# Normalized tiles parked in attention buffers, weight loads and first projections moved ahead of attention

## The diff under test

Normalized tiles 4 to 11 move from `Wo` to four pairs of slices of `OFM`, two slices of `Pb`, and `Qs` and `Ks`, which are all unused until the first attention. `Wo` is loaded by one DMA in the first stage, and no longer in eight pieces during and after the first attention; `Wv`'s first half is requested right behind `W3`, and its second half when the first V products are done. The first half of V is computed at the end of the first stage, and at tile 26 for the second segment; the first query and key projections go ahead of `down` of tile 3, and to tile 26. The query/key weights of the second segment's first two head pairs are loaded at tiles 19 and 21, its V weights at tile 23 and no longer at tile 21.

```diff
 def attention_steps(seg, fill):
 
-    yield ("q", seg, 0)
-    yield ("k", seg, 0)
-    for kc in range(NQ):
-        yield ("v", seg, 0, kc)
     for hp in range(8):
...
         yield ("pnorm", seg, hp, 3)
-        if seg == 0 and hp % 2 == 1:
-            yield ("wo", hp // 2)
...
         yield from after.get(m, ())
+        if m in (54, 55, 56, 57):
+            yield ("v", 0, 0, m - 54)
...
     yield from first_steps()
     for n in range(4):
+        if n == 3:
+            yield ("q", 0, 0)
+            yield ("k", 0, 0)
...
         for n in range(4 * g, 4 * g + 4):
-            if g == 3:
-                yield ("wo", 4 + n % 4)
...
+            if n == 19:
+                yield ("wqk", 8)
             if n == 21:
+                yield ("wqk", 9)
+            if n == 23:
                 yield ("wv", 2)
+            if n == 26:
+                for kc in range(NQ):
+                    yield ("v", 1, 0, kc)
+                yield ("q", 1, 0)
+                yield ("k", 1, 0)
     yield from attention_steps(1, 20)
...
         def xn_at(n):
             if 4 <= n < 12:
-                return Wo[:, n - 4, :].rearrange("p (c t) -> p c t", c=CI)
+                k = n - 4
+                place = (OFM[:, 2 * k:2 * k + 2, :].rearrange("p a t -> p (a t)") if k < 4 else
+                         Pb[:, k - 3].rearrange("p c h k -> p (c h k)") if k < 6 else
+                         (Qs, Ks)[k - 6][:, :, :].rearrange("p a t -> p (a t)"))
+                return place.rearrange("p (c t) -> p c t", c=CI)
             return XN[:, n % 8, :, :]
...
                 gp.dma_start(out=W3[:], in_=dw3.rearrange("b p c -> p b c")).then_inc(d_w3, 16)
+                load_wv(0)
...
                             load_x(k)
+                        if at[0] == BATCH_OF[10]:
+                            gp.dma_start(out=Wo[:], in_=dwo.rearrange("k p c -> p k c")).then_inc(d_wo, 16)
                         if at[0] == BATCH_OF[14]:
                             gp.wait_ge(v_xn, 16)
                             load_wqk(0)
-                            load_wv(0)
                             load_wqk(1)
-                    elif st == "wo":
-                        (k,) = at
-                        if k == 0:
-                            gp.wait_ge(p_gu, max(GU_LAST[n] for n in range(4, 12)) + 1)
-                        gp.dma_start(out=Wo[:, k, :], in_=dwo[k], max_dma_last_dim=2048).then_inc(d_wo, 16)
+                    elif st == "wqk":
+                        load_wqk(*at)
...
-                        if n + NWQK < 16:
+                        if n + NWQK < 16 and n + NWQK not in (8, 9):
                             load_wqk(n + NWQK)
```

More of the change, by code:

```diff
@@ L601, in bank_wait, with wait_attended @@
                             t_.wait_ge(*free[b])
+                def wait_attended(seg):
+                    if seg == 0:
+                        t_.wait_ge(a_tr, TR_NO[("xt", 15)] + 1)
+                    else:
+                        for a in (30, 31):
+                            t_.wait_ge(d_xt[a % 2], 16 * ((a - 16) // 2 + 1))
                 for st, *at in steps():
@@ L661, in _ @@
                             if m in ATT0:
-                                t_.wait_ge(d_wo, 8 * 16)
+                                t_.wait_ge(d_wo, 16)
                                 t_.wait_ge(a_av, 8 if m == 12 else 16)
@@ L680, in _ @@
                         if st == "q" and hp == 0:
[L681 to L685, removed]
+                            wait_attended(seg)
                         t_.wait_ge(d_wqk[n % NWQK], 16 * (n // NWQK + 1))
@@ L698, in _ @@
                         t_.wait_ge(d_wv, 16 * (2 * seg + half + 1))
+                        if half == 0 and kc == 0:
+                            wait_attended(seg)
                         bank_wait(b)
```

## The computation

```python
xn = _layernorm(x)
x  = x + attention(xn) + ffn(xn)

# attention: of every 2048 tokens, each 4th one (512 tokens) attends; 16 heads of 64
qkv    = xi @ w_in.T + b_in
scores = q @ k.T / sqrt(64), causal
out    = softmax(scores) @ v @ w_out.T + b_out       # zero for the other tokens

# ffn: 8 experts of width 128, the best 6 per token, and a shared one of width 256
out_shared = silu(xf @ ws1) * (xf @ ws2) @ ws3
h          = silu(xf @ w1[e]) * (xf @ w2[e])
out_routed = sum over e of gate[e] * (h @ w3[e])
```

## Baseline

| | before |
|---|---|
| time, median of 3 runs | 706.3 us (705.51 to 708.99) |
| profiled execution, its own time | 706.14 us |
| span of its slowest core (core 0) | 704.6 us |
| spans of the 8 cores | 687.9 to 704.6 us |
| TensorE (PE) busy | 607.8 us, 86% of the span |
| VectorE (DVE) busy | 336.0 us, 48% |
| ScalarE (ACT) busy | 250.1 us, 35% |
| chain that ended last, by engine | PE 60%, DMA 16%, DVE 10%, ACT 6%, issue 6% |
| transposes in that chain | PT from hse 5%, HT from hse 4%, PT from hss 4% |
| GpSimd's DMA queue | 69.24 MB, 46.4% of 16 engines' span |
| SyncE's DMA queue | 27.02 MB, 29.8% |

### Profiler output for the unedited kernel

How to read it: one execution, slowest core, us unless ns; L and a number is a source line. 1 busy time by engine, 2 the same in 40 slices (tenths; PEclk the granted TensorE clock), 3 DMA queues, 4 the chain that set the end, 5 groups by cost and what they waited for, 6 DMA issues and landing times.

```text
span 704.6 us, 11750 instructions; the slowest of 8 cores (687.9 to 704.6 us)
## 1 busy us (share of the span) xinstructions
PE 607.8 (86%) x3336; PEld 300.7 (43%) x3336; DVE 336.0 (48%) x940; ACT 250.1 (35%) x627; POOL 94.7 (13%) x143
## 2 busy tenths in 40 slices
PE   1589899998938959378989999999897999779996
PEld 1464554443414424144544445455342444354442
DVE  4655545552433636354554336455436466552311
ACT  2345635420423524233442223433344445431100
POOL 1400000101210201020102310110011110130021
PEclk9999999999988989679999999999999899988999
DMA  8899902779999998981975663899849898751132
GB/s 221 202 195 193 228 11 64 115 133 173 205 145 137 186 128 153 123 160 25 160 134 119 140 159 84 205 191 100 125 77 169 167 191 162 164 109 27 32 104 90
DMA packets 120366, 97.02 MB, mean 138 GB/s; under 512 B 95840, under 2 KB 97904, under 8 KB 120304
## 3 DMA queue, kind: packets, MB, share of 16 engines
q0 software_dynamic: 25456, 69.24, 46.4%
q1 hardware_dynamic: 94848, 27.02, 29.8%
HBM read 79.21 MB, written 16.78 MB: 136 GB/s over the span
## 4 chain that ended last, share of the span: by engine, by line
PE 60%; DMA 16%; DVE 10%; ACT 6%; issue 6%; SPq 1%; DVEq 1%; ACTq 0%; POOLq 0%; POOL 0%
PE PS L623 31%; PE PS L667 12%; DMA PT<-hse 5%; PE PS L690 5%; DMA HT<-hse 4%; PE PS L671 4%; DMA PT<-hss 4%; PE PS L701 4%; DVE nmx L867 2%; DVE bns L754 2%; DMA res<-x 2%; PE PS L738 1%; ACT Pb L949 1%; ACT hse L949 1%; ACT L898 1%
## 5 line engine op out<-in xcount | busy, mean ns | idle before, releaser
L623 PE MATMUL PS<-Wgu,XN 128*128 128x512 bf16 x768 | 173.7, 385 | 2.8 <-DVE hse L837 2.8
L837 DVE SCALAR_TENSOR_TENSOR hse<-sil,gate,PS 128x128 bf16<-128x128 bf16 x256 | 76.4, 344 | 139.0 <-ACT sil L898 125.7
L667 PE MATMUL PS<-W,HT 128*128 128x512 bf16 x560 | 132.5, 386 | 0.2 <-issue 0.2
L898 ACT ACTIVATE sil<-PS 128x256 bf16<-128x256 f32 (+1 forms) x192 | 63.2, 348 | 173.4 <-PE PS L623 155.0
L623 PEld LDWEIGHTS PS<-Wgu,XN 128*128 128x128 bf16 x768 | 75.2, 99 | 93.3 <-issue 10.0
L667 PEld LDWEIGHTS PS<-W,HT 128*128 128x128 bf16 x560 | 54.5, 99 | 63.2 <-issue 4.4
L850 DVE TENSOR_TENSOR res<-PS,res 128x512 f32<-128x512 f32 x64 | 44.0, 689 | 64.8 <-PE PS L671 39.6
L867 DVE TENSOR_REDUCE nmx<-PS 128x2 f32<-128x256 f32 (+1 forms) x64 | 52.2, 815 | 41.9 <-PE PS L720 41.9
L690 PE MATMUL PS<-XN,Wqk 128*128 128x512 bf16 x256 | 64.4, 398 | 0.0
L623 PE MATMUL PS<-Wsh,XN 128*128 128x256 bf16 (+1 forms) x384 | 53.0, 305 | 11.9 <-ACT OFM L959 5.0
L623 PE MATMUL PS<-Wgu,Wo 128*128 128x512 bf16 x256 | 57.9, 379 | 0.0
(11 more groups left out here) (86 smaller groups left out, 584.4 us busy)
## 6 DMA issues: line engine op xcount, KB each, us to landing
res<-x POOLq DMA_DIRECT2D x32, 512.0 KB, 7.2
out<-res POOLq DMA_DIRECT2D x32, 512.0 KB, 4.2
XF<-x POOLq DMA_DIRECT2D x20, 512.0 KB, 5.8
Wqk<-wqk POOLq DMA_DIRECT2D x16, 512.0 KB, 8.3
Wgu<-wgu POOLq DMA_DIRECT2D x4, 1024.0 KB, 21.6
Wv<-wv POOLq DMA_DIRECT2D x4, 1024.0 KB, 11.9
W<-w POOLq DMA_DIRECT2D x1, 2560.0 KB, 50.7
Wqk<-x POOLq DMA_DIRECT2D x4, 512.0 KB, 15.7
```

Source lines behind the costliest of these rows:

```text
L623: ins = t_.matmul(PS[:, b, 0:nk], xn[:, ci, :], w[:, ci, k0:k0 + nk], start=(ci == 0), stop=(ci == CI - 1))
L667: ins = t_.matmul(PS[:, h, :], ht[:, k, :], W3[:, k, cols], start=(k == 0), stop=(k == NB - 1 and not 0 <= attended < 4))
L837: ins = v.scalar_tensor_tensor(h[:, 128 * k:128 * (k + 1)], s[:, 128 * k:128 * (k + 1)], gate[:, n % 16, e:e + 1], PS[:, b, 256 + 128 * k: ...
L898: s.activation(out=sil[:, i % 4, 0:nk], in_=PS[:, b, 0:nk], func=AF.Silu).then_inc(a_sil, 1)
```

## A guess before measuring

The prediction took TensorE to set the pace in the first attention, except for three waits for transposed probabilities. From 706.3 us it took 31 there and 1 in the second attention, giving 674 us, range 663 to 690.

## Measured

The edit saved 3.3% of the run time.

The kernel became faster: four runs took 683.07 to 709.97 us, median 690.11, and the ratio to the time before is 0.9667, with a 95% interval from 0.9621 to 0.9713. The ratio leaves out runs in which some cores took longer at a lower granted clock, the median does not, and the profiles of two of the experiments (output weights in pieces again, and query and key weights cut) are of runs that it would leave out. So the change is worth 3.3%, or 23.5 us of the 707.0 us that the kernel before took over its four runs.

A forecast was written before the change was run, and what follows sets the result against it.

The forecast's parts named there:

- second and third stop of TensorE: First attention, before probability-times-V products: 7.68 and 9.69 us, transposes late behind output-weight pieces issued at 242.05 and 275.30 us.
- the first stop: First attention, before a probability-times-V product: 12.80 us behind the second V-weight half, to go with an earlier request.
- the 30.2 us of the three stops: First attention: TensorE's three waits for transposed probabilities, 12.80, 7.68 and 9.69 us, nearly all expected to go.
- the way to the other side: Residual, output and query/key transfers also delay transposes: waits stay about 30 us, tile 26 stalls 7; 713 us; slower 0.04.
- 31 us from the first attention: Expected gain there: nearly all of the 30.2 us of waits and most of 5 us of slow matmuls.
- 1 us elsewhere: Second attention: gain from moving V, queries and keys ahead, less a possible cost at tile 26.
- the 5 us estimated for slow matmuls: First attention: matmuls running slow after the three stops, estimated at 5 us in all, most expected to go.
- the early loads: First stage: TensorE has work throughout and transfers have slack, so nothing was counted for loading output and V weights there.
- The stall feared at tile 26: V at tile 26 needs the normalized tile 31 about 7 us earlier, which may cost as much as moving ahead saves.
- The second attention's wait of 4.1 us: The probability-times-V product waits once, 4.1 us, behind its V weights; moving V, queries and keys ahead should save it.

## Review

### Why the prediction was right in its main mechanism and too large in its sum

**The main cause.** The change is faster mainly because the output weights no longer arrive in pieces during the first attention. The prediction said that the second and third stop of TensorE there, 7.68 and 9.69 us before a product of probabilities and V, come from such pieces, which hold up the probability transposes sent next to them. Both stops are gone in the changed kernel. With the output weights put back in pieces and the rest of the change kept, the first attention went back from 110.4 to 125.6 us (123.7 before the change; medians of the eight cores), and the median span to 687.4 to 695.3 us in four runs. With the output weights moved alone, the median span was 671.7 and 672.9 us in the two fastest runs, where the whole change has 671.1 to 675.8 and the kernel before 696.1 to 704.3. So the output weights alone give the whole gain, and putting them back takes 15 to 24 us of it away. What the rest of the change is worth with the pieces in place, some microseconds, goes at least in part with the third stop: it was 5.8 to 11.0 us before, but 1.8 to 4.3 us with the pieces back and the query and key weights of the second segment's head pair 1 loaded later, and at most 2.2 us with that load kept and the pieces gone. The prediction gave this stop to the piece alone; the runs give it to both together.

**The step that failed.** The prediction held that the first stop, 12.80 us, "falls behind the second half of the V weights", so that requesting them earlier would remove it, and it counted nearly all of the 30.2 us of the three stops as gone. The earlier request, at 158 us in place of 181, did not remove it. TensorE's idle time from the first score product to the first product with V was 13.4 us before and 13.9 us after, in the median core, and loading just an eighth of those weights left 11.8 us, with a single wait of 19.9 us on one core. With the output weights moved alone and those V weights requested at 181 us as before, it was only 8.5 us.

What holds the first transposes is, in the main, what is in flight beside them: with the query and key weights of head pairs 3 and 4, requested at 189 and 199 us, cut to an eighth, the idle time fell to 3.6 us and the first attention to 98.5 us. These loads were thus worth about 12 us (110.4 less 98.5); as that run leaves out bytes that the kernel needs, it does not show how much of this could be had. In the prediction, nearness in time was taken for cause. Query and key transfers were named only in the way to the other side, where all three stops would stay; for the first stop that way came true. The 8.5 us say that the output weights had a share in the first stop too, which the prediction did not see. In the kernel before, a piece was requested while TensorE stood there (200.4 to 213.2 us on core 0):

```profile
204.29 0.72 POOL L568 DMA_DIRECT2D Wo<-wo  x1
```

That the earlier V steps did not help, and perhaps took back what the output weights gave at this stop, has a likely reason that the traces show and no run isolates. V used to lie between the `down` steps and the first score product; now the first `down` step starts at 160.9 us (median core, 149.8 before), and only 21 us of work in place of 30 separate it from the first score product. The burst of stores and residual loads that those steps set off now runs closer to the first transposes.

**The sum.** Predicted were 31 us from the first attention and 1 us elsewhere, 32 in all; 23.5 were measured. In the medians the first attention gave 13.3 us: the first stop remained, and with it its slow projection (3.54 us against 1.89 at the full clock of 2.4 GHz; the granted clock was 0.56 of it while TensorE stood still from 205 to 222 us, 0.53 during the projection and 1.00 behind it). How much of the 5 us estimated for slow matmuls went was not measured by itself. Part of the miss was made good by luck, by 6.9 us from tiles 12 to 27 and 2.3 us from the stretch behind the second attention, in the median, which the prediction had at nothing. About half of the 6.9 us at least goes with the output weights: 204.7 us with these moved alone, 209.0 with the pieces back, 212.3 before; four of the eight pieces used to be loaded there. Why these stretches became shorter, no run shows. The ratio gives 683 us from the 706.3 us that the prediction started from, inside its range of 663 to 690; the median of the four runs, 690.1, lies at the range's edge.

**The rest.** The first stage took the early loads as forecast: its start grew by just 1.5 us, and TensorE waited 1.53 us in front of two of the V products. The stall feared at tile 26 was 0.5 us, not 7. The second attention's wait of 4.1 us was that of one core (0.4 to 4.1 us over the eight); afterwards it is at most 0.8, but the stage's median, 96.9 and 97.6 us, did not fall.

The Trainium skill bears on the stop. In "DMA: Bandwidth & Descriptors", section "Issuing engines are not separate DMA queues", it says that transfers started by different engines share the same 16 DMA engines and interleave. The trace agrees: the transposes go through SyncE's queue and the loads through GpSimd's, and yet from 183 to 222 us on core 2 a transpose took 13.8 us to land in the median and 25.0 at most, and 6.9 and 11.2 us with two loads of the other queue cut to an eighth.

### What to carry to other kernels

A weight load that nobody waits for can still set the pace: look for what shares the DMA engines with the one small transfer that is waited for, and move the large load to a stage with room, here the first one, where 4 MB of output weights came with no more than 1.5 us. To find which load is to blame, cut equal bytes from each candidate in turn; here the load that had landed 35 us before the wait could be removed with next to no effect. Run each part of a change alone as well: here one part gave the whole gain by itself, and only the run without it showed that the rest is not quite worthless.

### What the runs showed of the hardware

In this kernel, bytes taken away were worth something only where they would have been in flight. On core 2, 1.75 MB less at 158 us lowered the DMA engines' share from 0.82 to 0.45 in the next 12 us and left TensorE idle from 205 to 222 us all the same (0.60 us busy); 1.75 MB less at 189 to 199 us gave it 15 us of work in that stretch. Whether the kind of load matters besides its bytes stays open.

The cores of one execution differ by more than the effects sought: the same stop lasted 7.1 us on one core and 18.4 on another of the changed kernel, and the first attention took 103.8 to 117.2 us. With eight cores, one core's trace can't size such a wait.
